# R-GCN layer on one core: edge coefficients from a matmul with a diagonal of comp instead of three VectorE operations

## The diff under test

PE makes the coefficients. ACT first writes all edge types as floats to a table in DRAM (`typ_table`). In each of its cycles SP then loads the types of the next superstep ahead of its row fetches, repeated so that partition (t, r) holds the types of 5 tiles for relation r (`list_kinds`). DVE compares them with the partition's relation in one operation (`compare_types`, step 4). PE multiplies the result by `comp_diag`, a block diagonal of `comp`, in 5 matmuls into `p_out[REST]` ahead of group 8 (`make_coefficients`), and DVE copies 264 numbers to `w_coef` at step 8 (`keep_coefficients`). The turn of the tile `SHARED` moves from step 8 to step 7, as its bank is now used at 8. The first superstep still makes its coefficients in the old way, and DVE then makes `comp_diag` with four small operations; it waits for the table's write first, as the raw types lie in the same memory.

```diff
@@ -76,9 +76,12 @@
     AHEAD_STEPS = (6, 7, 8, 10)
-    TURNS = ((2, (AHEAD_ACT, AHEAD_DVE)), (6, (FULL_DVE, FULL_ACT)), (8, (SHARED,)), (9, (LAST_ACT,)))
+    TURNS = ((2, (AHEAD_ACT, AHEAD_DVE)), (6, (FULL_DVE, FULL_ACT)), (7, (SHARED,)), (9, (LAST_ACT,)))
     NEV = len(TURNS)
     RELATIONS = 4
+    COEFS = 8
+    KT = P // NR
+    KBL = -(-ST // KT)
     NCT = len(COL_TILES)
...
@@ -111,6 +115,7 @@
     row_table = nc.dram_tensor("row_table", [S_LAST, P], I32, kind="Internal").ap()
+    typ_table = nc.dram_tensor("typ_table", [EB * P, P], F32, kind="Internal").ap()
     agg_table = nc.dram_tensor("agg_table", [AGG_ROWS, DB], F32, kind="Internal").ap()
@@ -208,6 +213,13 @@
         typ_comp = typ_comp_mem[:, :].rearrange("p (t b r) -> p t b r", b=NB, r=NR)
+        assert 2 * KBL * P <= ST * NB * NR
+        kinds = typ_comp_mem[:, 0:KBL * P].rearrange("p (k e) -> p k e", e=P)
+        which = typ_comp_mem[:, KBL * P:2 * KBL * P].rearrange("p (k e) -> p k e", e=P)
+        at = 2 * KBL * P
+        comp_diag = typ_comp_mem[:, at:at + KT * NB].rearrange("p (t b) -> p t b", b=NB)
+        relation = typ_comp_mem[:, at + KT * NB:at + KT * NB + 1]
+        assert at + KT * NB + 1 <= ST * NB * NR
         here = sb("here", [P, 2, GT, WIN])
...
@@ -505,6 +523,12 @@
             sp.wait_ge(s_hr, 16)
+            def list_kinds(s):
+
+                types = typ_table[bass.ds(s * ST, KBL * KT), :].rearrange("(t k) e -> t (k e)", t=KT)
+                sp.dma_start(kinds.rearrange("p k e -> p (k e)"),
+                             types.unsqueeze(1).to_broadcast([KT, NR, KBL * P])).then_inc(s_kind, 16)
+
             def list_rows(s):
@@ -563,6 +587,8 @@
                     list_rows(s)
+                    hold(sp, s_which, s)
+                    list_kinds(s + 1)
                     hold(sp, s_agg, s * SG - SG + (SP_TILE[0] + 1))
@@ -580,7 +606,12 @@
                 list_columns(COL0)
+                sp.wait_ge(s_typtab, 16)
+                sp.wait_ge(s_coef0, 3)
+                list_kinds(1)
                 for s in range(1, COL0):
+                    sp.wait_ge(s_which, s)
+                    list_kinds(s + 1)
                     for k in range(BLOCKS):
@@ -794,12 +825,28 @@
 
+            def make_coefficients(s):
+
+                hold(pe, s_which, s)
+                if not (isinstance(s, int) and s == 1):
+                    hold(pe, s_coef, s - 1)
+                if isinstance(s, int) and s - 1 == BUILD:
+                    pe.wait_ge(s_hTe, BLOCKS)
+                if with_columns(s - 1):
+                    hold(pe, s_ev, (s - 1 - COL0) * NEV + len([1 for at, _ in TURNS if at < COEFS]))
+                to = p_out[REST][:, 0:KT * KBL * NB].rearrange("p (t k b) -> p k t b", k=KBL, b=NB)
+                for k in range(KBL):
+                    last = nc.tensor.matmul(to[:, k, :, :], which[:, k, :], comp_diag, start=True, stop=True)
+                last.then_inc(s_cpe, 1)
+
             def turn_before(s, j):
 
                 for n, (at, tiles) in enumerate(TURNS):
                     if j == at and with_turn(s, n):
                         for i in tiles:
                             columns_copied(s, i)
+                        if at > COEFS:
+                            hold(pe, s_coef, s + 1)
                         if n:
@@ -813,8 +860,11 @@
                             pe.wait_ge(s_res[1], BUILD - 1)
+                            pe.wait_ge(s_coef, BUILD)
                         turn_blocks(batch_of(j))
                     turn_before(s, j)
+                    if groups == SG and j == COEFS:
+                        make_coefficients(s + 1)
                     group(s, j, groups)
@@ -947,6 +997,9 @@
                     as_float(i + 1)
+                if i == 3:
+                    act.wait_ge(s_flt, 4)
+                    act.dma_start(typ_table.rearrange("(b t) e -> t b e", t=P), rawf[TYP][:, :, :]).then_inc(s_typtab, 16)
 
@@ -1209,28 +1262,51 @@
 
-            def relations(s):
-
-                if not (isinstance(s, int) and s == 0):
-                    dve.wait_ge(s_coef, s * 3)
+            def first_coefficients():
+
+                by_relation = typ_is[:, 0:KT * NB, :].rearrange("p (t b) r -> p t b r", b=NB)
+                of_row = ident[:, :].rearrange("p (t r) -> p t r", r=NR)
                 nc.vector.tensor_tensor(typ_is[:, 0:ST, :],
-                                        typT[:, bass.ds(s * ST, ST)].unsqueeze(2).to_broadcast([P, ST, NR]),
+                                        typT[:, 0:ST].unsqueeze(2).to_broadcast([P, ST, NR]),
                                         w_rel.unsqueeze(1).to_broadcast([P, ST, NR]),
-                                        ALU.is_equal).then_inc(s_coef, 1)
-                dve.wait_ge(s_coef, s * 3 + 1)
+                                        ALU.is_equal).then_inc(s_coef0, 1)
+                dve.wait_ge(s_typtab, 16)
+                dve.wait_ge(s_coef0, 1)
                 nc.vector.tensor_tensor(typ_comp[:, 0:ST, :, :],
                                         typ_is[:, 0:ST, :].unsqueeze(2).to_broadcast([P, ST, NB, NR]),
                                         w_comp.unsqueeze(1).to_broadcast([P, ST, NB, NR]),
-                                        ALU.mult).then_inc(s_coef, 1)
-
-            def coefficients(s):
-
-                if not (isinstance(s, int) and s == 0):
-                    dve.wait_ge(s_M, s * SG)
-                dve.wait_ge(s_coef, s * 3 + 2)
+                                        ALU.mult).then_inc(s_coef0, 1)
+                dve.wait_ge(s_coef0, 2)
                 nc.vector.tensor_reduce(w_coef.rearrange("p t b -> p (t b)"),
                                         typ_comp[:, 0:ST, :, :].rearrange("p t b r -> p (t b) r"),
-                                        AX, ALU.add).then_inc(s_coef, 1)
+                                        AX, ALU.add).then_inc(s_coef0, 1)
+                dve.wait_ge(s_const, 5)
+                dve.wait_ge(s_coef0, 3)
+                nc.vector.tensor_tensor(typ_is[:, 0:KT, :], of_row, iota_rel[:, :].unsqueeze(1).to_broadcast([P, KT, NR]),
+                                        ALU.mult).then_inc(s_diag, 1)
+                dve.wait_ge(s_diag, 1)
+                nc.vector.tensor_reduce(relation[:, :], typ_is[:, 0:KT, :].rearrange("p t r -> p (t r)"),
+                                        AX, ALU.add).then_inc(s_diag, 1)
+                dve.wait_ge(s_diag, 2)
+                nc.vector.tensor_tensor(by_relation, of_row.unsqueeze(2).to_broadcast([P, KT, NB, NR]),
+                                        comp_b.unsqueeze(1).to_broadcast([P, KT, NB, NR]), ALU.mult).then_inc(s_diag, 1)
+                dve.wait_ge(s_diag, 3)
+                nc.vector.tensor_reduce(comp_diag[:, :, :].rearrange("p t b -> p (t b)"), typ_is[:, 0:KT * NB, :],
+                                        AX, ALU.add).then_inc(s_diag, 1)
+
+            def compare_types(s):
+
+                hold(dve, s_kind, s * 16)
+                if not (isinstance(s, int) and s == 1):
+                    dve.wait_ge(s_cpe, s - 1)
+                nc.vector.tensor_tensor(which.rearrange("p k e -> p (k e)"), kinds.rearrange("p k e -> p (k e)"),
+                                        relation[:, :].to_broadcast([P, KBL * P]), ALU.is_equal).then_inc(s_which, 1)
+
+            def keep_coefficients(s):
+
+                hold(dve, s_cpe, s)
+                dve.wait_ge(s_M, s * SG)
+                nc.vector.tensor_copy(w_coef.rearrange("p t b -> p (t b)"), p_out[REST][:, 0:ST * NB]).then_inc(s_coef, 1)
 
@@ -1246,8 +1322,10 @@
                 g = s * SG + j
-                if j == 0:
-                    hold(dve, s_coef, s * 3 + 3)
+                if isinstance(s, int) and s == 0:
+                    dve.wait_ge(s_coef0, 3)
+                elif j == 0:
+                    hold(dve, s_coef, s)
                 if not (isinstance(s, int) and s == 0 and j < MS):
...
@@ -1416,13 +1493,13 @@
                         make_M(s, j + 2)
-                    elif groups == SG and j == SG - 2:
-                        coefficients(s + 1)
                     if first and j == SG - 1:
                         make_M(s + 1, 0)
                         flush(s, j, off[j])
                     if groups == SG and j == RELATIONS:
-                        relations(s + 1)
+                        compare_types(s + 1)
+                    if groups == SG and j == COEFS:
+                        keep_coefficients(s + 1)
                     if j + 3 < groups:
```

More of the change, by code:

```diff
@@ L95, in build_rgcn @@
     EB = -(-NT // P)
+    assert KT * NR == P and S_LAST * ST + KBL * KT <= EB * P
     FULL_T, REST_E = E // P, E % P
@@ L315, in build_rgcn @@
         s_rows = sem("s_rows")
+        s_coef0 = sem("s_coef0")
+        s_diag = sem("s_diag")
         s_coef = sem("s_coef")
+        s_typtab = sem("s_typtab")
+        s_kind = sem("s_kind")
+        s_which = sem("s_which")
+        s_cpe = sem("s_cpe")
         s_here = sem("s_here")
```

(3 more changed lines are left out.)

## What the kernel has to compute

```python
W = einsum('rb,bio->rio', comp, basis)          # comp 8x4, basis 4x256x256
h_all = einsum('ni,rio->nro', h, W)             # 6250 nodes, 256 wide
agg = segment_sum(h_all[src, edge_types], dst)
g = gelu(agg + h @ loop_w + h_bias + h)
out = x + layernorm(g) * ln_gamma + ln_beta     # float32 throughout
```

## Where the time went without the edit

| | |
|---|---|
| time, median of 3 runs | 1856.26 us (1855.71 to 1857.22) |
| the profiled execution | 1856.87 us |
| its span in the trace | 1855.1 us |
| busy: POOL, ACT, DVE, PE | 75%, 72%, 70%, 70% |
| mean granted TensorE clock | 0.855 |
| DMA over the span | 128 GB/s read and written; the gathers' queue has 191.76 MB |
| chain that ended last, by engine | POOL 38%, issue 21%, DVE 14%, ACT 10%, PE 7% |

### Its profile

How to read it: one execution, slowest core, us unless ns; L and a number is a source line. 1 busy time by engine, 2 the same in 40 slices (tenths; PEclk the granted TensorE clock), 3 DMA queues, 4 the chain that set the end, 5 groups by cost and what they waited for, 6 DMA issues and landing times.

```text
span 1855.1 us, 54263 instructions
## 1 busy us (share of the span) xinstructions
PE 1293.8 (70%) x8021; PEld 1188.6 (64%) x8021; DVE 1289.9 (70%) x8514; ACT 1333.1 (72%) x10140; POOL 1386.6 (75%) x1485
## 2 busy tenths in 40 slices
PE   2387777667676676786776866767768677777687
PEld 1376566667666676675666766666657666666676
DVE  6983147677777776776776776767767767677673
ACT  4753328887787777778777777777787777777774
POOL 7777777777777777777777777777777777777774
PEclk9997788888889888897888888989888888788788
DMA  9734734434444434434444444444343444443432
GB/s 332 263 106 140 213 115 117 124 116 117 125 117 117 125 108 126 117 115 125 116 117 125 116 117 125 116 118 120 113 125 116 118 125 116 118 124 109 125 115 76
DMA packets 113717, 239.69 MB, mean 129 GB/s; under 512 B 30013, under 2 KB 64586, under 8 KB 113432
## 3 DMA queue, kind: packets, MB, share of 16 engines
q0 software_dynamic: 70208, 191.76, 35.9%
q1 hardware_dynamic: 41964, 39.07, 6.7%
q10 hardware_dynamic: 1260, 6.40, 0.8%
HBM read 224.31 MB, written 12.81 MB: 128 GB/s over the span
## 4 chain that ended last, share of the span: by engine, by line
POOL 38%; issue 21%; DVE 14%; ACT 10%; PE 7%; DVEq 4%; DMA 2%; ACTq 2%; SPq 1%; POOLq 1%
POOL gath L641 38%; DVE early L1388 7%; PE p_sum L760 4%; ACT early L1004 4%; ACT dstT L1004 3%; DVEq L1373 3%; DVE M L1254 1%; ACTq L996 1%; PE p_out L710 1%; DVE bn_g L1179 1%; DMA early<-h_table 1%; ACT L893 1%; ACT L889 1%; SPq L469 1%; DVE acc L1353 1%
## 5 line engine op out<-in xcount | busy, mean ns | idle before, releaser
L641 POOL DMA_INDIRECT gath<-h_table,src_now x1397 | 1320.8, 945 | 425.8 <-issue 420.6
L760 PE MATMUL p_sum<-M,gath 128*128 128x128 f32 x6400 | 957.0, 319 | 353.7 <-DMA gath<-h_table,src_now 198.6
L760 PEld LDWEIGHTS p_sum<-M,gath 128*128 128x128 f32 x6400 | 924.7, 232 | 386.4 <-issue 277.0
L1004 ACT COPY early<-hT 128x2 f32 x6848 | 671.6, 190 | 190.1 <-issue 188.2
L1388 DVE TENSOR_TENSOR early<-hT,p_wide 128x2 f32<-128x2 f32 x6848 | 518.2, 153 | 41.7 <-issue 39.5
L1353 DVE TENSOR_TENSOR acc<-acc,p_sum 128x256 f32 x269 | 113.2, 421 | 379.5 <-PE p_sum L760 192.2
L1004 ACT COPY dstT<-hT 128x2 f32 x2688 | 262.4, 190 | 100.9 <-issue 100.8
L1254 DVE TENSOR_TENSOR M<-here,p_wide 128x768 f32<-128x768 f32 x269 | 255.4, 950 | 68.5 <-issue 63.6
L710 PE MATMUL p_out<-basis_sb,acc 128*128 128x256 f32 (+1 forms) x784 | 183.6, 389 | 8.4 <-DVE acc L1353 8.4
L710 PEld LDWEIGHTS p_out<-basis_sb,acc 128*128 128x128 f32 (+1 forms) x784 | 152.6, 195 | 33.4 <-issue 10.4
L1240 DVE TENSOR_TENSOR here<-dloc,p_wide 128x192 f32<-128x192 f32 x269 | 93.6, 348 | 3.2
(11 more groups left out here) (114 smaller groups left out, 709.6 us busy)
## 6 DMA issues: line engine op xcount, KB each, us to landing
gath<-h_table SPq DMA_DIRECT2D x2688, 1.0 KB
gath<-h_table,src_now POOLq DMA_INDIRECT x1397
hT<-in_x SPq DMA_DIRECT2D x8, 768.0 KB, 10.5
h_table<-hT ACTq DMA_DIRECT2D x8, 768.0 KB, 7.4
x_nt<-in_x SPq DMA_DIRECT2D x48, 128.0 KB
h_nt<-h_table SPq DMA_DIRECT2D x48, 128.0 KB
early<-h_table SPq DMA_DIRECT2D x48, 128.0 KB, 3.5
out<-y_nt SPq DMA_DIRECT2D x48, 128.0 KB
```

The source lines that it names most:

```text
L641: pool.indirect_dma_start(to, None, table, bass.IndirectOffsetOnAxis(ap=index, axis=0)).then_inc(semaphore, 16)
L760: last = nc.tensor.matmul(p_sum[j % MS][:, half * P:(half + 1) * P], rows_at(s, j)[:, t, half * P:(half + 1) * P], M[:, j % MS, t, :, :].r ...
L1004: done = nc.scalar.copy(gT[i][:, :, e:e + 1], hT[:, :, bass.ds(at[k], 1)])
```

## A guess before measuring

POOL's gapless gathers were taken to bound the kernel; DVE's 99 us saving would become idle time and the start's 3 to 5 us be absorbed, so no measurable change: 1855.2 us, range 1851.8 to 1858.8.

## On the chip

Change in run time: +0.37%.

| | before | changed |
|---|---|---|
| median of 8 runs | 1855.99 us (1854.93 to 1857.50) | 1862.38 us (1861.67 to 1864.35) |
| ratio | | 1.0037 (95% interval 1.0027 to 1.0046) |
| the profiled execution | 1856.87 us | 1861.86 us |
| its span | 1855.1 us | 1860.1 us |
| busy: POOL, DVE, PE | 1386.6, 1289.9, 1293.8 us | 1391.5, 1191.6, 1327.1 us |

The changed kernel is slower by 0.37% in the ratio of the runs; the two medians lie 6.4 us apart. The two profiled executions differ by 5.0 us.

The account below looks back on a forecast made before the run.

Parts of the forecast that it names:

- none of it lies on GpSimd's path: Supersteps: added compare, copy, five matmuls and load leave the gathers' pace alone; the saving becomes idle time of DVE.
- The strongest way to the other side: Start: late table write holds DVE some 20 us, second superstep 8 us late, 1864 us; slower by over 0.2% had 0.08.
- slack of about 11 us: Start: PE's first group at 71.96 us, POOL's first gather that could wait for it at 87.07; absorbs 3 to 5 us.
- GpSimd's row of gathers: 19.5 to 1833 us: one gather every 1.25 us without a gap, each taking 0.95 us; their number stays unchanged.
- DVE's saving: Supersteps: three operations (5.40 us) go, compare and copy come; 4.1 us less each, some 99 us in 24.
- The gain of 1 to 2 us hoped for at the end: Last full superstep: group 10's 2.88 us wait for DVE's copy; lighter DVE may bring that copy forward 1 to 2 us.

## Review

### Why the prediction was wrong

**The cause of the measured outcome.** The change replaces DVE operations that read at most one operand from SBUF by a compare that reads two from there, and such an operation holds off a GpSimd gather that is about to start. GpSimd issues one gather every 1.25 us from the start to 22 us before the end without a gap, so each delay goes straight into the time. In the profiled executions 16 gathers became longer by 5.03 us together, GpSimd's last gather started 5.07 us later, and the span grew from 1855.1 to 1860.1 us. With one column of the compare moved to PSUM and all else of the change kept, the kernel took 1857.27 us (ratio to the kernel before 1.0005, 0.9996 to 1.0014), which is 5.1 us less than the changed kernel, and no gather in the supersteps was longer than 0.963 us. In the kernel before, 96 added compares cost 8.1 us with both operands in SBUF and nothing measurable (ratio 1.0002, 0.9993 to 1.0011) with one of them in PSUM.

**The step that failed.** The prediction said of everything added, compare, copy, matmuls and load, that none of it lies on GpSimd's path, because it counted only what gathers wait for by semaphore: free places and staged indices. The compare has no semaphore with GpSimd at all, and still 15 of 24 compares delayed a gather. Each of these 15 gathers ends 0.81 to 0.82 us after the compare's end, where a gather takes 0.95 us alone; so a compare of 0.82 us costs at most about 0.82 - 0.13 = 0.69 us, and the longest measured gather, 1.59 us, is 0.65 us above its usual 0.95. The delay doesn't show in the list of waits: it lengthens the gather's own record, and the longest wait of GpSimd reads 0.3 us before and after. It shows in the maximum of the gather's duration (1592 ns against 962).

**What the prediction could have used.** The Trainium skill, "GPSIMD Engine Reference", section Specifications, says that GpSimd shares its SBUF interfaces with VectorE and that VectorE instructions with two SBUF inputs contend with it. The trace agrees: such operations held 16 gathers back, and 96 added compares with one operand in PSUM held none. The rows of the kernel before hinted at it: its frequent DVE operations in the supersteps, `here`, `M`, the column copies and the three replaced ones, read at most one operand from SBUF, and even a column of ones lies in PSUM (the few that read two in the supersteps last 0.16 us). The Trainium skill, "SBUF — State Buffer", section Who interferes with whom, narrows the rule to GpSimd instructions that read SBUF, and infers that generating descriptors is not touched by such a VectorE operation. For these gathers, which take their row numbers from SBUF, the measurement decides: they are held. That it is the reading of the row numbers which is held fits the small window at a gather's start, but no run here tells it apart from the rest of the instruction.

**The strongest way to the other side was another one.** The forecast saw a slower kernel only if the write of the table of types came late in the first 60 us and held DVE for some 20 us, past a slack of about 11 us (which leaves 9 us, where it reckoned with 8). The write was issued at 41.7 us and landed 16.8 us later, and PE's first group started at 77.05 us instead of 71.96. GpSimd's slack took these 5.1 us up, as forecast: its first gather of the second superstep started at 87.55 us instead of 87.07, and the 0.5 us come from one gather lengthened at 64.5 us by another DVE operation with two SBUF operands.

**What was right.** GpSimd's row of gathers sets the end, and DVE's saving is worth nothing here. DVE's busy time fell by 98.3 us (99 forecast). With the collision taken away, all of that saving in place gave no gain that could be measured (1857.27 us against 1855.82). The compare took 0.82 us (0.85 forecast), the copy 0.44 us (0.43 forecast) and the five matmuls 1.24 us a superstep (about 1 forecast). The gain of 1 to 2 us hoped for at the end did not come: PE's wait for DVE's copy in the last full superstep was 3.60 us instead of 2.88, and from the last gather's end to the end of the span it stayed 21.7 us.

**What stays open.** The medians differ by 6.4 us and the two profiled executions by 5.0 us. Which compares meet a gather depends on how the two engines' steps fall together, so it can differ from run to run; the trace shows one execution. The stretch behind the last gather also differs between single executions: 21.7 us before and after, but 19.4 to 22.0 us in the three other profiled kernels. Why is not shown.

### What to carry to other kernels

Where one engine's instructions follow each other without a gap, look at what a change does to the length of those instructions, not only at what they wait for; the list of waits is blind to it. Beside a row of GpSimd gathers, give each frequent DVE operation at most one SBUF operand and keep the other, often a column or a small table that is broadcast, in PSUM: here that gave back 5.1 of the 6.4 us, with one column, and what was left can't be told from noise. Work taken from an engine that has idle time anyway gave nothing here, so even a small cost to the engine that sets the end decides the sign.

### What the runs showed of the hardware that was not expected

An added DVE operation of 0.70 us, 96 times in the kernel before, cost 8.1 us with both operands in SBUF and nothing measurable (ratio 1.0002) with one of them in PSUM; its own duration was 702 against 697 ns. In the changed kernel a gather was held only if it started while the compare ran: a compare that started 0.07 us or more behind the gather's start and ended ahead of the next gather's start changed no duration. Where the gather started 0.02 to 0.03 us behind the compare, in 3 of the 24 cases, DVE gave way instead, and its compare took 0.88 to 0.89 us in place of 0.82; at 0.04 us the gather was held.
